# The end of the attention stage: a reordered last chunk, direct waits, copies on VectorE, and squares moved

## The edit

The diff, cut to its core. `hold` keeps the increment of a semaphore behind a wait only where the chunk number is a register, that is inside the loop; elsewhere the next instruction carries the wait itself. In the last chunk VectorE gets its order spelt out: `shifts` and `weights_of` stand ahead of the masks of pair 2, `placed` behind them. VectorE, not GpSimd, copies the last chunk's rows and tags. Square 0 stands ahead of the last turn of outputs, square 6 between the last chunk's turned rows and its logits; 20 squares are in the stage in place of 26; three (20 to 22) stand behind the barrier ahead of the first block, and three (23 to 25) at ticks 3, 6 and 9 of the blocks.

```diff
+        last_rows = [kT[:, k * 2 * WIDE:(k + 1) * 2 * WIDE] for k in range(2)]
...
         def squares_at(m):
+            if m == 0:
+                return [bank[:, :] for bank in proj]
             return [bank[:, m % 2 * 512:m % 2 * 512 + 512] for bank in (score, av)]
+
+        def hold(engine, j):
+
+            if not isinstance(j, int):
+                engine.sem_inc(front.held, 1)
...
             for p in range(PAIRS):
                 step(LAST, p, True)
+            squares_kept(0)
             spread(LAST - 1)
-            squares_kept(0, SQUARED_FIRST[0])
+            squares_kept(1)
             rows_of(LAST)
             sorted_columns(LAST)
-            squares_kept(SQUARED_FIRST[0], SQUARED_FIRST[1])
+            squares_kept(2)
+            squares_kept(3)
             spread(LAST)
-            squares_kept(SQUARED_FIRST[1], SQUARED_FIRST[2])
+            squares_kept(4)
...
             def deviations(j):
                 pool.wait_ge(s["sort"], at(j, SORT_STEPS, DEVIATING))
-                pool.sem_inc(front.held, 1)
+                hold(pool, j)
...
             sent_off(LAST - 2, range(6, 8))
             landed(LAST - 2)
+            rows_copied(LAST - 1)
             deviations(LAST)
-            rows_kept(LAST - 1)
+            tags_copied(LAST - 1)
             sent_off(LAST - 1, range(8))
-            rows_kept(LAST, [kT[:, k * 2 * WIDE:(k + 1) * 2 * WIDE] for k in range(2)])
-            sent_off(LAST, range(8), [kT[:, k * 2 * WIDE:(k + 1) * 2 * WIDE] for k in range(2)], last_slot)
-            pool.wait_ge(s["taken"], at(CHUNKS, 3, 1))
+            pool.wait_ge(s["taken"], at(LAST, 3, 3))
+            sent_off(LAST, range(8), last_rows, last_slot)
             pool.wait_ge(s["sorted"], NSORTED * CHUNKS)
...
             for p in range(PAIRS):
                 step(LAST, p, last=True)
+            pe.wait_ge(s["v"], CHUNKS * PAIRS)
+            pe.wait_ge(s["gate"], CHUNKS * PAIRS)
+            squares_of(0)
             pe.wait_ge(s["yT"], at(LAST, 4, PAIRS))
             outputs_turned(LAST, PAIRS - 1)
             pe.wait_ge(s["sort"], at(LAST - 1, SORT_STEPS, LOGITS_READ))
             combined(LAST)
 
-            pe.wait_ge(s["v"], CHUNKS * PAIRS)
-            pe.wait_ge(s["gate"], CHUNKS * PAIRS)
+            pe.wait_ge(squares.copied, 1)
             counted(LAST - 1, proj[0])
             pe.wait_ge(s["yT"], at(LAST, 4, PAIRS + 1))
-            squares_of(0, SQUARED_FIRST[0])
+            squares_of(1)
             rows_turned(LAST)
+            squares_of(2)
             logits_of(LAST, proj[1])
-            squares_of(SQUARED_FIRST[0], SQUARED_FIRST[1])
+            squares_of(3)
             pe.wait_ge(s["put"], at(LAST - 1, PLACED, SUMS_READ))
             counted(LAST, proj[0])
-            squares_of(SQUARED_FIRST[1], SQUARED_FIRST[2])
+            squares_of(4)
...
             def after(j, n):
                 dve.wait_ge(s["sort"], at(j, SORT_STEPS, n))
-                dve.sem_inc(front.held, 1)
+                hold(dve, j)
...
-            for p in range(PAIRS):
-                step(LAST, p, last=True)
+            step(LAST, 0, last=True)
+            masked(LAST, 1)
+            gated(LAST, 0)
+            divided(LAST, 1, lambda k: feature(LAST, 3, k))
+            shifts(LAST - 1)
+            weights_of(LAST - 2)
+            masked(LAST, 2)
+            gated(LAST, 1)
+            placed(LAST - 2)
+            divided(LAST, 2, lambda k: None)
+            masked(LAST, 3)
+            gated(LAST, 2)
+            logits_read(LAST - 1)
+            divided(LAST, 3, lambda k: None)
             gated(LAST, PAIRS - 1)
             chosen(LAST - 1)
             added(LAST)
...
             blocks_of(slice(0, LAST))
+            dve.wait_ge(s["sort_cols"], at(LAST, SORT_PARTS, ROWS_MADE))
+            for k in range(2):
+                dve.tensor_copy(rows4(last_rows[k])[:, :, 0:D], wide(xr[:, :]))
             logits_read(LAST, proj[1])
             chosen(LAST)
             weights_of(LAST)
+            dve.wait_ge(s["put"], at(LAST, PLACED, WEIGHED))
+            for k in range(2):
+                dve.tensor_copy(rows4(last_rows[k])[:, :, D:TAGGED], tag3[:, k * BATCH:(k + 1) * BATCH]).then_inc(s["taken"], 1)
             placed(LAST, proj[0], last_slot)
...
-SQUARED_FIRST = (6, 9, 26)
+SQUARED_FIRST = (0, 1, 6, 7, 9, 20)
+SQUARED_AHEAD = 3
...
+            for m in AHEAD_OF_BLOCKS:
+                squares.multiplied(pe, m, *ahead_banks(m), turns=2)
             rows_turned(0)
             rows_turned(1)
             hidden_of(0)
+            pe.wait_ge(squares.copied, AHEAD_OF_BLOCKS[-1] + 1)
...
             weights(0)
+            squares.kept(act, AHEAD_OF_BLOCKS[0], *ahead_banks(AHEAD_OF_BLOCKS[0]))
+            squares.kept(act, AHEAD_OF_BLOCKS[1], *ahead_banks(AHEAD_OF_BLOCKS[1]))
             weights(1)
+            squares.kept(act, AHEAD_OF_BLOCKS[2], *ahead_banks(AHEAD_OF_BLOCKS[2]))
```

More of the change, by code:

```diff
@@ L341, in spread, with squares_kept @@
                 act.activation(odds[:, :], apart[:, :], ACT.Exp).then_inc(s["sort_cols"], 1)
-            def squares_kept(begin, end):
-                for m in range(begin, end):
+            def squares_kept(part):
+                for m in range(*SQUARED_FIRST[part:part + 2]):
                     squares.kept(act, m, *squares_at(m))
@@ L423, in deviations, with rows_copied, tags_copied, rows_kept @@
                 pool.wait_ge(s["sort"], at(j, SORT_STEPS, DEVIATING))
-                pool.sem_inc(front.held, 1)
+                hold(pool, j)
                 pool.tensor_tensor(of.rstd[:, bass.ds(j * BATCH, BATCH)], of.vpe[:, bass.ds(j * BATCH, BATCH)],
                                    of.mhalf[:, 0:BATCH], ALU.pow).then_inc(s["powed"], 1)
-            def rows_kept(j, copies=sent_rows):
+            def rows_copied(j):
                 pool.wait_ge(s["sort_cols"], at(j, SORT_PARTS, ROWS_MADE))
-                pool.sem_inc(front.held, 1)
+                hold(pool, j)
                 for k in range(2):
-                    pool.tensor_copy(rows4(copies[k])[:, :, 0:D], wide(xr[:, :]))
+                    pool.tensor_copy(rows4(sent_rows[k])[:, :, 0:D], wide(xr[:, :]))
+            def tags_copied(j):
                 pool.wait_ge(s["put"], at(j, PLACED, WEIGHED))
-                pool.sem_inc(front.held, 1)
+                hold(pool, j)
                 for k in range(2):
-                    pool.tensor_copy(rows4(copies[k])[:, :, D:TAGGED], tag3[:, k * BATCH:(k + 1) * BATCH]
+                    pool.tensor_copy(rows4(sent_rows[k])[:, :, D:TAGGED], tag3[:, k * BATCH:(k + 1) * BATCH]
                                      ).then_inc(s["taken"], 1)
                 pool.wait_ge(s["taken"], at(j, 3, 3))
-                pool.sem_inc(front.held, 1)
+                hold(pool, j)
                 pool.tensor_scalar(ids, ids, float(P), None, ALU.add).then_inc(s["taken"], 1)
+            def rows_kept(j):
+                rows_copied(j)
+                tags_copied(j)
             def sent_off(j, which, copies=sent_rows, slots=slot):
@@ L629, in outputs_turned, with squares_of @@
                 mm.then_inc(s["ytr"], 1)
-            def squares_of(begin, end):
+            def squares_of(part):
                 pe.wait_ge(s["zeroed"], 11)
-                for m in range(begin, end):
+                for m in range(*SQUARED_FIRST[part:part + 2]):
                     squares.multiplied(pe, m, *squares_at(m), turns=2)
@@ L833, in added @@
                 dve.wait_ge(s["res"], at(i, 1, 2))
-                dve.sem_inc(front.held, 1)
+                hold(dve, i)
             def after(j, n):
                 dve.wait_ge(s["sort"], at(j, SORT_STEPS, n))
-                dve.sem_inc(front.held, 1)
+                hold(dve, j)
             def moments(j):
@@ L1781, in mixed_space_phase, with ahead_banks @@
         SQUARED, RESPONDED = 13, 40
+        AHEAD_OF_BLOCKS = range(SQUARED_FIRST[-1], SQUARED_FIRST[-1] + SQUARED_AHEAD)
+        BESIDE_FIRST = {3: 23, 6: 24, 9: 25}
         def squares_due(t):
+            if t in BESIDE_FIRST:
+                return BESIDE_FIRST[t]
             k, part = divmod(t - SQUARED, PERIOD)
-            m = SQUARED_FIRST[-1] + 2 * k + part
-            return m if part < 2 and SQUARED_FIRST[-1] <= m < NSQUARES else None
+            m = BESIDE_FIRST[9] + 1 + 2 * k + part
+            return m if part < 2 and BESIDE_FIRST[9] < m < NSQUARES else None
+        def ahead_banks(m):
+            return (squares_b, squares_c) if m % 2 else (pb[4], pb[5])
+        assert AHEAD_OF_BLOCKS[-1] + 1 == BESIDE_FIRST[3]
         assert squares_due(RESPONDED - 2) == NSQUARES - 1
```

## The program it belongs to

```
x = x + linear_attention(layernorm(x))     # 8 heads, per-head decay, gated output
x = x + mixture(layernorm(x))              # 8 experts; logits = x @ router_w.T; best 2 of 8, softmax weights
x = x + state_space(rmsnorm(x))            # h_t = h_{t-1} A_d + u_t B_d ; y_t = h_t C_d, for each channel d
x = x + routed_ffn(layernorm(x))           # 8 experts with a capacity, and a shared one
```

## Baseline

| what | value |
|---|---|
| time, median of 3 runs | 944.99 us (939.58 to 947.14) |
| the profiled execution, its own time | 938.59 us |
| its span | 936.8 us |
| busy share of the span: TensorE, VectorE, ScalarE, GpSimd | 91%, 56%, 49%, 49% |
| granted TensorE clock, 300 to 320 us | 1.00 |
| granted clock, 320 to 330 us and 330 to 340 us | 0.70 and 0.84 |
| granted clock, 340 to 350 us and 350 to 360 us | 0.95 and 0.66 |
| granted clock, 360 to 370 us and 370 to 380 us | 1.00 and 0.93 |
| granted clock, 380 to 390 us and 390 to 400 us | 0.73 and 1.00 |
| last chunk: sum onto xs (VectorE L832) begins | 342.03 us |
| last chunk: places ready (VectorE L937) | 364.08 us, 0.17 us long |
| last indirect DMA of the stage issued (GpSimd L449) | 374.16 us, 0.97 us long |
| last copy of a square in the stage (ScalarE L1678) | 376.55 us, 0.41 us long |
| first instruction behind the barrier (GpSimd L1824) | 377.32 us |
| first block: rows turned (TensorE L1890), first result sent (GpSimd L1836) | 380.32 us, 388.30 us |

### One profiled run, no edit

The page is one execution under the profiler, slowest core; times in us unless marked ns, Lnnn a source line. Parts: engine busy times, 40 slices in busy tenths (PEclk is TensorE's granted clock), DMA queues, the critical chain, the costliest instruction groups (busy, mean ns, idle before and its releaser), DMA issues. The chain is left out here.

```text
span 936.8 us, 24831 instructions
## 1 busy us (share of the span) xinstructions
PE 851.1 (91%) x9254; PEld 720.8 (77%) x9254; DVE 527.6 (56%) x1536; ACT 460.2 (49%) x1028; POOL 454.5 (49%) x476
## 2 busy tenths in 40 slices
PE   3999999999999879798996799999958979999996
PEld 1777777778777779787784599999945769999994
DVE  5666676765766753336888774463767622222226
ACT  5545353544535325656886674433325424444455
POOL 3233344434345436377785201247040677677774
PEclk9999999999999988899999699999979979999998
DMA  7776910000000001244333000000050132333246
GB/s 241 251 274 252 378 66 12 17 6 23 9 15 16 16 19 47 81 125 128 107 106 68 4 1 3 3 3 1 1 228 1 49 90 85 80 90 89 82 118 179
DMA packets 72145, 78.75 MB, mean 84 GB/s; under 512 B 14285, under 2 KB 55892, under 8 KB 71536
## 3 DMA queue, kind: packets, MB, share of 16 engines
q1 hardware_dynamic: 61024, 59.02, 19.8%
q0 software_dynamic: 9152, 16.84, 5.5%
q10 hardware_dynamic: 1872, 1.58, 0.5%
HBM read 31.79 MB, written 47.64 MB: 85 GB/s over the span
## 5 line engine op out<-in xcount | busy, mean ns | idle before, releaser
L459 POOL TENSOR_TENSOR attn_qd<-attn_qT,attn_qpow 128x512 f32<-128x512 f32 x32 | 51.2, 1601 | 127.7 <-DVE attn_qT L793 127.7
L1367 ACT ACTIVATE routed_hT<-routed_hid,routed_B 128x256 f32<-128x256 f32 x160 | 65.7, 470 | 89.7 <-PE routed_hid L1285 89.7
L1836 POOL DMA_INDIRECT mixed<-ssm_H,ssm_target x78 | 82.2, 1053 | 35.7 <-issue 18.5
L1199 POOL DMA_INDIRECT results<-routed_outs,routed_target x80 | 78.0, 975 | 27.0 <-issue 16.8
L1184 POOL DMA_INDIRECT queue_in<-routed_XN,routed_slot x64 | 63.4, 991 | 44.4 <-DVE routed_slot L1477 22.2
L1285 PE MATMUL routed_hid<-routed_cols,routed_W 128*128 128x256 f32 x320 | 78.2, 389 | 0.0
L1297 PE MATMUL routed_outp<-routed_W,routed_hT 128*128 128x128 f32 x640 | 77.8, 275 | 0.0
L1297 PEld LDWEIGHTS routed_outp<-routed_W,routed_hT 128*128 128x128 f32 x640 | 74.7, 192 | 0.1
L449 POOL DMA_INDIRECT sorted_rows<-attn_sent_rows,attn_slot x56 | 57.3, 1023 | 18.3 <-issue 14.1
L1285 PEld LDWEIGHTS routed_hid<-routed_cols,routed_W 128*128 128x128 f32 x320 | 59.6, 196 | 6.8
L323 ACT ACTIVATE attn_kd<-attn_turn,attn_kpow 128x256 f32<-128x256 f32 x56 | 23.5, 470 | 79.2 <-PE attn_turn L608 79.2
(11 more groups left out here) (353 smaller groups left out, 2222.8 us busy)
## 6 DMA issues: line engine op xcount, KB each, us to landing
sorted_rows<-attn_vacant SPq DMA_DIRECT2D x8, 2080.0 KB, 8.7
queue_in<-attn_empty SPq DMA_DIRECT2D x8, 645.0 KB, 6.6
routed_rows<-queue_in SPq DMA_DIRECT2D x40, 129.0 KB, 2.3
ssm_H<-sorted_rows SPq DMA_DIRECT2D x39, 130.0 KB, 2.3
results<-attn_zero SPq DMA_DIRECT2D x8, 512.0 KB, 8.2
ssm_turn_buf<-mixed SPq DMA_DIRECT2D x16, 256.0 KB, 3.4
routed_W<-m1w SPq DMA_DIRECT2D x2, 2048.0 KB, 10.0
xs<-x SPq DMA_DIRECT2D x8, 256.0 KB, 4.2
```

The costliest lines, as they stand in the source:

```text
L459: pool.tensor_tensor(wide(of_pair(qd, p)), wide(of_pair(qT, p)), qpow[:, p * P:(p + 1) * P].unsqueeze(1).to_broadcast([P, BATCH, P]), ALU. ...
L1199: pool.indirect_dma_start(results, bass.IndirectOffsetOnAxis(target[:, n:n + 1], 0), outs[t % KEPT_BACK][:, j * P:(j + 1) * P], None, boun ...
L1367: last = act.activation(hT[t % 2][:, m * GROUP:(m + 1) * GROUP], banks[q % 4][:, (m % 2) * GROUP:(m % 2 + 1) * GROUP], ACT.Silu, bias=B1[: ...
L1836: pool.indirect_dma_start(results, bass.IndirectOffsetOnAxis(target[:, 2 * q + j:2 * q + j + 1], 0), outs[q][:, j * P:(j + 1) * P], None, ...
```

## Expected

The prediction took the last chunk's dependent chain, ending in eight indirect DMAs on GpSimd, as the bound. Savings of 1.7, 3.8 and 0.9 us less 0.3 us gave 6.1 us; with 2 us delay and 1.5 us back, 939.5 us, range 934.5 to 945.

## Measured

Change in run time: -1.2%.

The changed kernel takes 930.97 us (median of 4 runs, 927.94 to 933.42) against 944.47 us for the kernel before on the same chip. The ratio is 0.9883 with a 95% interval of 0.9847 to 0.992, that is 1.2% faster, about 11 us. The two medians lie 13.5 us apart, the ratio puts the gain at 11 us, and the text goes by the ratio. The forecast was 939.5 us. The profiled execution took 930.42 us and its span is 928.6 us, 8.2 us under that of before; this span counts one execution of each kernel, so the ratio says more of the time, and the traces say where it lies.

The account below looks back on a forecast made before the run.

Parts of the forecast that it names:

- some 35 small steps of the last chunk's chain: Last chunk's chain, some 25 steps behind the sum and about ten ahead of the gain: about 0.11 us each, 3.8 us together.
- a wait of TensorE ahead of the values of pair 2: Last chunk: TensorE idle 2.30 us because VectorE masked late; placing moved behind the masks saves 1.7 us.
- The stalls beside GpSimd's copies: Last chunk: without GpSimd's copies 0.9 us of stalls go; the two tag copies on VectorE cost 0.3 us.
- its risks: Strongest way to the other side: three squares and the one before the logits at half clock delay the first block, 947 us.
- Both ends of the barrier: Last DMA goes out at 374.16 us, copies of squares end at 376.96 us, barrier opens at 377.32 us: both need shortening.
- Behind the barrier: Three squares ahead of the first block, started at low clock: 2 us of delay, 1.5 us back from faster first blocks.

## Review

### Why the prediction was right and wrong

The direction and the place were right, the size was half. The forecast was a gain of 6.1 us at the places of the last chunk (the table rows that its tokens are sent to, with which VectorE's chain of small steps ends) and a time of 939.5 us; the traces show 10.0 us there and 10.6 us at the barrier behind the stage, and the time is 930.97 us, a ratio of 0.9883 (0.9847 to 0.992).

**The main cause** is that the small steps carry their waits themselves. With everything else in place and only the increments put back behind the waits, the kernel took 941.17 us, a ratio of 0.9976 (0.9939 to 1.0013): 8.8 us of the roughly 11 us are gone. With the direct waits as the only change the places came at 354.40 us in the trace, against 354.07 with the whole change and 364.08 before. They are needed but not enough: that kernel took 937.81 us, a ratio of 0.996.

**The step that failed** is the count of what is saved in the attention stage. The forecast had 3.8 us for some 35 small steps of the last chunk's chain, 1.7 us for a wait of TensorE ahead of the values of pair 2, and 0.6 us for the copies. The price of one step was right: 0.34 us before, 0.22 us after, 0.11 to 0.12 us each. So was the amount where the forecast counted the steps: with the increments put back, the way from the last chunk's sum onto xs to its places took 4.1 us longer than in the changed kernel. Two things were put at nothing.

First, the same waits became direct in the unrolled chunks ahead of the last one; the last chunk's first mask starts at 313.28 us instead of 315.29, and with the increments back it is 315.87. This size is rough, as the nine traces with direct waits have that mask between 311.69 and 314.71 us.

Second, the forecast priced TensorE's wait without the clock of the matmuls behind it, and the stretch from the first mask to the sum became 3.6 us shorter, not 1.7. Before, TensorE sat idle 2.30 us for the masks of pair 2, its granted clock then read 0.50, and values, scores and the combination of the last chunk (the 32 matmuls ahead of the sum, later and again at 0.50 for a part) took 2.00, 2.08 and 5.44 us. With direct waits alone the wait was 1.12 us, the clock read 1.00 from 320 to 340 us, and the same work took 1.19, 1.16 and 3.81 us. The values and scores, first before, then with direct waits alone:

```profile
324.65 2.00 PE L619 MATMUL attn_av<-attn_v,attn_a 128*64 128x65 f32 x32 [2.30 <-DVE attn_a L805]
327.63 2.08 PE L563 MATMUL attn_score<-attn_qT,attn_kT 64*128 64x128 f32 x16
```
```profile
321.70 1.19 PE L624 MATMUL attn_av<-attn_v,attn_a 128*64 128x65 f32 x32 [1.12 <-DVE attn_a L810]
323.41 1.16 PE L568 MATMUL attn_score<-attn_qT,attn_kT 64*128 64x128 f32 x16
```

These three make 3.4 us of the 5.0 us that the direct waits alone save between first mask and sum; the forecast had none of it. Of the 10.0 us at the places, then, 2.0 us had not been counted, 3.6 us stand where 1.7 were forecast, the steps and copies behind the sum gave 5.7 us in place of 4.4, and the logits took back 1.3 us.

The forecast also added up terms that overlap. From the first mask to the sum it was 26.74 us before, 21.76 with the direct waits alone, 23.23 with everything but them and 23.15 with the whole change: either way is enough to shorten this stretch, and both together don't shorten it further.

That the shorter wait kept the clock up is argued and not shown. No run changed that wait and nothing else, and the length of a wait doesn't settle the level: ahead of the last chunk's turned rows TensorE waits 2.29 us in the changed kernel, where the clock then reads 0.50, and as long with VectorE's old order put back, where it stays at 1.00. First the changed kernel, then the old order:

```profile
343.97 1.12 PE L599 MATMUL attn_turn<-attn_ident,attn_xr 128*128 128x128 f32 x4 [2.29 <-ACT attn_xr L339]
```
```profile
344.00 0.66 PE L599 MATMUL attn_turn<-attn_ident,attn_xr 128*128 128x128 f32 x4 [2.29 <-ACT attn_xr L339]
```

And in the changed kernel the clock fell at 327 us although TensorE had waited only 0.44 and 0.57 us since 322 us.

The Trainium skill, "TensorE: Matmul & The Clock Gate", section "What's actually happening", says that a gate holds the array's clock at 1.2 GHz by default and that activity releases it to 2.4 GHz. The trace agrees as far as these two levels go: in windows of 1 us the clock reads 0.50 or 1.00 but for those in which it changes.

**The order of the last chunk**, in which VectorE masks pair 2 ahead of the previous chunk's placing, was forecast to save 1.7 us; it saves nothing beside the direct waits. The masks of pair 2 did come earlier (319.75 instead of 321.12 us without the order), but pair 3 hardly did, TensorE fell to half clock at 327 us, and from first mask to sum the new order takes 23.15 us where the old one takes 21.76. With the order alone put back the kernel took 930.82 us, as quick as with it. With the increments put back behind the waits, the order (with the square that the change puts ahead of the last turn of outputs) does help: 23.23 us in place of 26.74 in one trace each.

**The stalls beside GpSimd's copies** were right in kind and size: the forecast was 0.9 us of stalls gone, less 0.3 us for the copies that VectorE now makes, 0.6 us net. The first of the weights' steps took 0.77 us beside GpSimd's copy,

```profile
359.96 0.77 DVE L907 TENSOR_SCALAR attn_whole<-attn_odds 128x4 f32<-128x4 f32 x1 [1.17 <-ACT attn_odds L341]
```

and takes 0.17 us after:

```profile
351.45 0.17 DVE L926 TENSOR_SCALAR attn_whole<-attn_odds 128x4 f32<-128x4 f32 x1 [0.27 <-ACT attn_odds L349]
```

The Trainium skill, "SBUF — State Buffer", section "SBUF: two separate sides", says that VectorE in some forms and GpSimd take turns at a shared pair of ports, and that the one that comes second stands still until the other's instruction is through. The trace agrees, 0.77 us beside the copy against 0.17 us without one. With the copies alone back on GpSimd the stretch from the logits to the places took 6.58 us in place of 5.94, and the kernel 935.38 us.

**The logits** cost time that the forecast had named only among its risks: from the gain (VectorE's copy of the norm's factor) to the logits read it is 6.78 us, where before it was 5.49. A square, a squaring of a matrix of the third layer on TensorE, stands ahead of them now, and it ran at half clock, 2.0 us long; with VectorE's old order, and the clock at 1.00, the same stretch took 5.37 us with that square in it.

**Both ends of the barrier**: the forecast said that the last chunk's DMAs and the last squares arrive there together and that both had to be shortened. That is right for the trace, small in the time. With all 26 squares left in the stage GpSimd waited 4.11 us at the barrier for them and it opened at 370.31 us in place of 366.74, but the kernel took 932.18 us, only 1.2 us more, within the interval.

**Behind the barrier** the forecast of 2 us of delay from three squares ahead of the first block, and of 1.5 us back, was right: the first rows are turned 4.93 us after the barrier in place of 3.00, and the first result leaves 10.83 us after it in place of 10.98. The squares take the low clock, 0.50 from 368 to 371 us, and the first block then runs at 1.00, where before it had 0.50 from 379 to 385 us; the lead of 10.7 us then stays to within 0.1 us up to 717 us.

**What stays open.** Direct waits alone took 937.81 us, and everything but them 941.17 us; the whole change gains about 5 us more than the two together. With direct waits and two squares put into TensorE's waits it is 934.79 us, and each kernel that has both lies between 930.82 and 935.38 us, each that lacks one (but for square 0, moved alone, in a single run of 936.79) between 937.81 and 941.17 us. The intervals of 934.79 and 938.98 us (direct waits, and six squares moved behind the barrier) overlap a little. So these two parts seem to belong together in the times, but the profiled executions don't show how: the mean clock of the timed runs is 0.962 to 0.968 in the first group and 0.957 to 0.960 in the second, and where the slower executions lost it was not recorded. One place shows in the traces, though. From the last result of the second stage to the first sums of the third layer eight of the eleven traces take 70.1 to 70.6 us, with some 20 us at the low level between 480 and 540 us; the other three take 73.0 to 74.1 us, with 27 to 31 us at that level. Which kernel falls into which group doesn't follow the change: with VectorE's old order put back one trace has 70.5 us and one 73.1.

### What to carry to other kernels

Price a chain of small steps by the pitch between two of them in the trace, and count all places where the same edit acts, not only the last chunk. Then look at the engine that waits for the chain, and at the clock of its matmuls behind the wait: here that made 3.4 us with the direct waits alone, nearly as much as the steps of the last chunk. An order that was right for slow steps should be judged again once the steps are quick.

### What the runs showed of the hardware

A wait followed by a separate increment costs a VectorE step about 0.11 us: 0.33 to 0.34 us from step to step, against 0.22 to 0.23 us when the step carries the wait itself. The same program varies by 1% from run to run on one core, 933.55 to 943.05 us with direct waits alone, and the mean granted clock varies with it, 0.957 to 0.966. A wait of TensorE of 2.3 us was followed by a clock of 0.50 in some traces and of 1.00 in others, and one of 1.1 us by 1.00, so its length alone doesn't tell the level; the 32 matmuls of the combination took 5.4 us where part of them ran at the low level and 3.8 us at the high one. A 128x4 step of VectorE took 0.77 us beside a copy by GpSimd and 0.17 us without one. The last layer, which no edit touched, took 209.3 to 216.1 us. So a single trace can be several us from the median at places that the change never touched: the kernel with direct waits and moved squares was 9.8 us ahead of before at its first result and 4.5 us ahead when the third layer's sums began.
